# A residual rebuilt by tokens on GpSimd, and one layout for the maxima of two sets of heads, in an audio tower

## The edit

The residual `x` in `x + o` came from `zres`, a copy of the feature-major `x`, by a product with the identity that opened the accumulation of the output product. Now GpSimd computes it by tokens from the stream `resid` and the mean and inverse root that VectorE noted in the first attention, adds the bias `bo`, and VectorE adds the result to the output product. The maxima of the two pairs of heads of a group (`n`) had a [128 x 124] block each and were turned in two sets of four; now they lie in different columns of one block and are turned together, and VectorE picks the rows of a set by a column of constants that is 1 on its rows and 0 elsewhere.

```diff
-C_ID, C_BLK, C_NEG, C_REV = 0, 128, 624, 632
+C_ID, C_BLK, C_NEG, C_SET, C_REV = 0, 128, 624, 625, 632
...
@@ -140,11 +140,12 @@
         ln_r = sb("ln_r", [128, NT])
         ln_t = sb("ln_t", [128, NT])
         ln_out = sb("ln_out", [R, NT, D])
-        mx2 = [sb(f"mx2_{i}", [R, NT, 2, 128]) for i in range(2)]
+        mx2 = [sb(f"mx2_{i}", [R, NT, 128]) for i in range(2)]
         mx1 = sb("mx1", [R, 128])
 
         val2 = sb("val2", [R, NT, H2, 32])
-        zres = sb("zres", [128, S])
+        z_mean = sb("z_mean", [R, B, NT])
+        z_root = sb("z_root", [R, B, NT])
         o_tok = sb("o_tok", [R, NT, D])
         picks = sb("picks", [R, NT + 1, NE])
         w2a = sb("w2a", [128, P_END])
...
@@ -195,6 +196,7 @@
         rden2 = sb("rden2", [R, NT * 4], ctx=a2)
         o_feat = sb("o_feat", [128, S], ctx=a2)
         u = sb("u", [R, NT, D], ctx=a2)
+        z_tok = sb("z_tok", [R, NT, D], ctx=a2)
         tc = sb("tc", [128, S], ctx=a2)
         lg = sb("lg", [R, NT, NE], ctx=a2)
         lmax = sb("lmax", [R, NT], ctx=a2)
@@ -259,6 +261,7 @@
             "v_made", "v_kept", "s_made", "max_done", "max_turned", "max_kept", "st_made", "exp_done"))
         pads_zero, seg_made, seg_kept, head_mixed, lt_made, h2_kept, z2_ready, z2_turned, z2_kept = (sem(n) for n in (
             "pads_zero", "seg_made", "seg_kept", "head_mixed", "lt_made", "h2_kept", "z2_ready", "z2_turned", "z2_kept"))
+        z_noted = sem("z_noted")
         w2_split, z2_split, zc_ready, zres_ready, zeroed = (sem(n) for n in (
             "w2_split", "z2_split", "zc_ready", "zres_ready", "zeroed"))
         p2_made, p2_less, xh_done, xl_done, xq_made, xk_made, q2_done, k2_done, qf_done, v2_made, v2_kept, k2_zero = (
@@ -657,9 +660,8 @@
                 m = b * G2 + g + 1
                 pe.wait_ge(max2_done, 8 * m + 8)
                 pair_free(pe, b, g, "turn")
-                for n in range(2):
-                    for t in range(NT):
-                        mm = pe.transpose(bank2(g, "turn")[:, n, t * R:(t + 1) * R], mx2[1 - g][:, t, n, :], ident[0:R, 0:R])
+                for t in range(NT):
+                    mm = pe.transpose(bank2(g, "turn")[:, 0, t * R:(t + 1) * R], mx2[1 - g][:, t, :], ident[0:R, 0:R])
                 mm.then_inc(max2_turned, 1)
 
             def score_unit(b, g, i):
@@ -711,15 +713,13 @@
 
             def out_product(b):
                 pe.wait_ge(of_kept, b + 1)
-                pe.wait_ge(zres_ready, b + 1)
                 if not isinstance(b, int) or b < B - 2:
                     pe.wait_ge(xl_done, 2 * b + 5)
                 else:
                     pe.wait_ge(rank_kept, b)
                 for t in range(NT):
                     tok = slice(t * R, (t + 1) * R)
-                    pe.matmul(tiles(pm)[:, t, :], zres[:, tok], ident, start=True, stop=False)
-                    mm = pe.matmul(tiles(pm)[:, t, :], o_feat[:, tok], w2a[:, P_WO:P_WO + D], start=False, stop=True)
+                    mm = pe.matmul(tiles(pm)[:, t, :], o_feat[:, tok], w2a[:, P_WO:P_WO + D], start=True, stop=True)
                 mm.then_inc(wo_made, 1)
 
             def turn_t(b):
@@ -1203,6 +1203,10 @@
                 dve.tensor_tensor(rb, rb, py[0:R, :], ALU.add).then_inc(h2_kept, 1)
                 dve.wait_ge(h2_kept, b + 1)
                 layer_norm(resid[:, bass.ds(b, 1), :].rearrange("p a (t n) -> p (a t) n", t=NT)).then_inc(z2_ready, 1)
+                hold(dve)
+                dve.tensor_copy(z_mean[:, bass.ds(b, 1), :].rearrange("p a t -> p (a t)"), ln_mv[:, :, 0])
+                hold(dve)
+                dve.tensor_copy(z_root[:, bass.ds(b, 1), :].rearrange("p a t -> p (a t)"), ln_r[0:R, :]).then_inc(z_noted, 1)
 
             def row1(b, first):
                 for h in range(H1):
@@ -1264,14 +1268,17 @@
 
                 t, n = unit(i)
                 dve.wait_ge(s2_made, 8 * (m + 1) + i + 1)
-                dve.tensor_reduce(mx2[1 - g][:, t, n, 32 + t:32 + t + 65:64], bank2(g, "max", i)[0:R, :, 0:S], AX.X,
+                dve.tensor_reduce(mx2[1 - g][:, t, 32 + 4 * n + t:32 + 4 * n + t + 65:64], bank2(g, "max", i)[0:R, :, 0:S], AX.X,
                                   ALU.max).then_inc(max2_done, 1)
 
             def keep_max2(m, g):
 
                 dve.wait_ge(max2_turned, m + 2)
-                dve.tensor_tensor(q2f[1 - g][:, :, :], q2[1 - g][:, :, :].bitcast(F32), bank2(g, "turn")[:, :, 0:S],
-                                  ALU.add).then_inc(qf_done, 1)
+                for n in range(2):
+                    last = dve.scalar_tensor_tensor(out=q2f[1 - g][:, n, :], in0=bank2(g, "turn")[:, 0, 0:S],
+                                                    scalar=cst[:, C_SET + n:C_SET + n + 1],
+                                                    in1=q2[1 - g][:, n, :].bitcast(F32), op0=ALU.mult, op1=ALU.add)
+                last.then_inc(qf_done, 1)
 
             def norm_o(m, g):
 
@@ -1286,7 +1293,8 @@
 
             def add_bias(b):
                 dve.wait_ge(wo_made, b + 1)
-                dve.tensor_tensor(u[:, :, :], tiles(pm), row(Q_BO), ALU.add).then_inc(u_done, 1)
+                dve.wait_ge(zres_ready, b + 1)
+                dve.tensor_tensor(u[:, :, :], tiles(pm), z_tok[:, :, :], ALU.add).then_inc(u_done, 1)
 
             def norm_u(b):
                 dve.wait_ge(u_done, b + 1)
@@ -1522,10 +1530,23 @@
                 pool.tensor_copy(zc[:, :], feat_b(b)).then_inc(zc_ready, 1)
 
             def keep_zres(b):
+
+                def each(a):
+                    return a[:, bass.ds(b, 1), :].rearrange("p a t -> p (a t)").unsqueeze(2).broadcast_to([R, NT, D])
+
                 if not isinstance(b, int) or b:
-                    pool.wait_ge(wo_made, b)
+                    pool.wait_ge(u_done, b)
                 hold(pool)
-                pool.tensor_copy(zres[:, :], feat_b(b)).then_inc(zres_ready, 1)
+                step.did(pool.tensor_tensor(z_tok[:, :, :], resid[:, bass.ds(b, 1), :].rearrange("p a (t n) -> p (a t) n", t=NT),
+                                            each(z_mean), ALU.subtract))
+                step.wait()
+                hold(pool)
+                step.did(pool.tensor_tensor(z_tok[:, :, :], z_tok[:, :, :], each(z_root), ALU.mult))
+                step.wait()
+                hold(pool)
+                pool.tensor_tensor(z_tok[:, :, :], z_tok[:, :, :], rows[:, Q_BO:Q_BO + D].unsqueeze(1).broadcast_to([R, NT, D]),
+                                   ALU.add).then_inc(zres_ready, 1)
+                pool.wait_ge(zres_ready, b + 1)
 
             def scale_t(b):
                 pool.wait_ge(ln3_done, b + 1)
@@ -1559,6 +1580,7 @@
             step.wait()
             pool.sem_inc(k2_zero, 2)
             pool.wait_ge(d_rows, 16)
+            pool.wait_ge(z_noted, B)
             split_z(0)
             keep_z(0)
 
@@ -1581,7 +1603,7 @@
             row2(0, False, False)
             row2(1, True, False)
             with pool.Fori(2, B - 1) as b:
-                step.loop(b - 2, 2)
+                step.loop(b - 2, 4)
                 row2(b, True, True)
                 step.end(B - 3)
             row2(B - 1, True, True, last=True)
@@ -1665,7 +1687,9 @@
     consts[:, C_ID:C_ID + 128] = np.eye(128)
     for t in range(NT):
         consts[p % 32 == t, C_BLK + t * R:C_BLK + (t + 1) * R] = -1.0
-    consts[:, C_NEG] = -(p % 64 // 4 == 8).astype(f32)
+    consts[:, C_NEG] = -(p % 64 // 8 == 4).astype(f32)
+    for n in range(2):
+        consts[:, C_SET + n] = p % 64 // 4 == 8 + n
     consts[:, C_REV:C_UP] = np.tile(NE - np.arange(NE), NT)
     consts[:R, C_UP:C_ONES] = np.triu(np.ones((R, R)), 1)
     consts[:, C_ONES:C_TOKEN] = 1.0
```

## What the kernel has to compute

```python
# x = layernorm(h): 16 x 496 tokens of 128 features, h = the stream after the first attention
q = (x @ Wq + bq).reshape(b, s, H, HD)
k = (x @ Wk + bk).reshape(b, s, H, HD)
v = (x @ Wv + bv).reshape(b, s, H, HD)
scores = jnp.einsum('bqhd,bkhd->bhqk', q, k) / jnp.sqrt(jnp.float32(HD))
attn = jax.nn.softmax(scores, axis=-1)
o = jnp.einsum('bhqk,bkhd->bqhd', attn, v).reshape(b, s, d) @ Wo + bo
h = _layernorm(x + o, ln1_g, ln1_b)
t = h.reshape(b * s, d)
probs = jax.nn.softmax(t @ gate_W + gate_b, axis=-1)
idx = jnp.argmax(probs, axis=-1)
...
```

## Where the time went without the edit

| | |
|---|---|
| time, median | 2327.22 us |
| profiled execution, its own time | 2332.26 us |
| its span | 2329.9 us |
| TensorE busy | 2136.8 us (92%) |
| VectorE busy | 1493.1 us (64%) |
| ScalarE busy | 1170.8 us (50%) |
| GpSimd busy | 338.8 us (15%) |
| chain that ended last | TensorE 81%, VectorE 11%, issue 5%, ScalarE 2% |
| 1200 to 1400 us (first attention), TensorE busy in each 100 us | 99.13, 97.68 us |
| 1500 to 2100 us (second attention), in each 100 us: TensorE | 88.74 to 90.43 us |
| the same: VectorE, ScalarE, GpSimd | 66.92 to 71.61, 59.55 to 64.17, 22.98 to 28.91 us |
| the same: granted clock | 1.00, and 0.98 in the last 100 us |

### Its profile

How to read it: one execution, slowest core, us unless ns; L and a number is a source line. 1 busy time by engine, 2 the same in 40 slices (tenths; PEclk the granted TensorE clock), 3 DMA queues, 4 the chain that set the end, 5 groups by cost and what they waited for, 6 DMA issues and landing times.

```text
span 2329.9 us, 40030 instructions
## 1 busy us (share of the span) xinstructions
PE 2136.8 (92%) x13433; PEld 1716.4 (74%) x13433; DVE 1493.1 (64%) x3600; ACT 1170.8 (50%) x1644; POOL 338.8 (15%) x495
## 2 busy tenths in 40 slices
PE   8689999999999999999999996989989989984797
PEld 3368988988898889888988884555555555552797
DVE  1467766676677667767766664667667677673343
ACT  2444544454445445544544443665665666652353
POOL 0000000000000000000000001122222222222354
PEclk9769999999999999999999997999999999996899
DMA  4000000000000000000000000000000000001784
GB/s 126 0 1 1 1 0 0 0 0 0 0 0 0 0 0 0 0 0 0 0 0 0 0 0 1 1 10 18 9 9 17 9 10 16 9 15 53 240 266 144
DMA packets 25717, 55.71 MB, mean 24 GB/s; under 512 B 10198, under 2 KB 10204, under 8 KB 25552
## 3 DMA queue, kind: packets, MB, share of 16 engines
q1 hardware_dynamic: 13392, 41.82, 5.8%
q0 software_dynamic: 11712, 12.37, 2.0%
q10 hardware_dynamic: 576, 1.06, 0.1%
HBM read 40.49 MB, written 15.68 MB: 24 GB/s over the span
## 4 chain that ended last, share of the span: by engine, by line
PE 81%; DVE 11%; issue 5%; ACT 2%; POOL 1%; DMA 1%; DVEq 0%; POOLq 0%; SPq 0%; ACTq 0%
PE ps L543 23%; PE ps L516 5%; PE ps L554 5%; PE ps L695 5%; PE ps L530 5%; PE ps L531 4%; DVE mx L1267 4%; PE ps L652 4%; PE ps L489 3%; PE ps L841 3%; PE ps L451 3%; PE ps L850 3%; PE ps L672 3%; PE ps L491 3%; PE ps L490 3%
## 5 line engine op out<-in xcount | busy, mean ns | idle before, releaser
L543 PE MATMUL ps<-val,prob 124*128 124x129 f32 x4864 | 606.0, 275 | 0.2 <-ACT prob L924 0.2
L543 PEld LDWEIGHTS ps<-val,prob 124*128 124x128 f32 x4864 | 592.0, 192 | 18.4 <-ACT prob L924 0.4
L1267 DVE TENSOR_REDUCE mx<-ps 124x2 f32<-124x992 f32 x256 | 301.5, 1191 | 144.3 <-PE ps L652 138.7
L924 ACT ACTIVATE prob<-ps 124x992 f32<-124x992 f32 x256 | 243.4, 998 | 252.1 <-PE ps L531 252.1
L1213 DVE TENSOR_REDUCE mx<-ps 124x2 f32<-124x992 f32 x256 | 293.0, 1186 | 100.1 <-PE ps L516 100.0
L981 ACT ACTIVATE prob<-ps 124x992 f32<-124x992 f32 x256 | 254.9, 998 | 140.7 <-PE ps L672 136.6
L1479 POOL MEMSET prob<- 124x64 f32 (+6 forms) x224 | 70.0, 313 | 1308.3 <-PE ps L523 1293.4
L1188 DVE TENSOR_SCALAR mixed<-ps,rden 128x16 f32<-128x16 f32 (+7 forms) x944 | 209.3, 332 | 6.6
L530 PE MATMUL ps<-xb,yb 68*124 68x496 f32 x512 | 210.9, 412 | 0.8 <-DVE xb L1194 0.8
L672 PE MATMUL ps<-q2f,k 128*124 128x496 f32 x512 | 170.2, 415 | 33.3 <-DVE mx L1267 31.6
L531 PE MATMUL ps<-xa,ya 128*124 128x496 f32 x512 | 199.6, 390 | 0.0
(11 more groups left out here) (177 smaller groups left out, 3256.8 us busy)
## 6 DMA issues: line engine op xcount, KB each, us to landing
we<-in_moe_w SPq DMA_DIRECT2D x39, 578.0 KB, 4.8
xr<-routed SPq DMA_DIRECT2D x39, 258.0 KB, 3.7
toks<-in_xt SPq DMA_DIRECT2D x4, 750.0 KB, 9.9
routed<-pad SPq DMA_DIRECT2D x5, 258.0 KB, 4.4
out<-y,xr POOLq DMA_INDIRECT x78
routed<-pad ACTq DMA_DIRECT2D x4, 258.0 KB, 4.4
mixed<-in_att_w SPq DMA_DIRECT2D x1, 1024.0 KB, 19.4
routed<-pay,place_i POOLq DMA_INDIRECT x64, 4.2
```

Source lines behind the costliest of these rows:

```text
L543: mm = pe.matmul(bank[:, at:at + D + 1], prob[h % 2][:, t, col:col + 128], val[:, t, h, :], start=opens and t == 0, stop=closes and t == N ...
L924: act.activation(prob[h % 2][:, 2 * half:2 * half + 2, offset(h):offset(h) + S], sc[0:R, 2 * half:2 * half + 2, 0:S], ACT.Exp, scale=1.0 / ...
L1267: dve.tensor_reduce(mx2[1 - g][:, t, n, 32 + t:32 + t + 65:64], bank2(g, "max", i)[0:R, :, 0:S], AX.X, ALU.max).then_inc(max2_done, 1)
```

## Measured

Run time went down by 1.1%.

The kernel after took 2302.77 us (four runs, 2299.71 to 2303.86), the kernel before in the same comparison 2327.06 us: a ratio of 0.9891, with a 95% interval of 0.9874 to 0.9908. That is 24.3 us less, between 21 and 29 us by the interval. The prediction was 2300 us, in a range of 2294 to 2312.

The account below looks back on a forecast made before the run. TensorE was taken to bound the second attention. Savings of 16 x 0.83 + 31 x 0.47 = 27.9 us, with 1 us given back, gave 2327.2 - 27 = 2300 us, range 2294 to 2312.

Parts of the forecast that it names:

- TensorE sets the pace of this stage: Second attention, 16 rows of 43.3 us: TensorE busy 89 to 90 of every 100 us, no idle time before the mix.
- The milder rival: Second attention: VectorE's maxima absorb some of the gain; no size and no chance of its own given.
- Eight passes less in the output product, 0.83 us: Second attention, TensorE: dropping the eight passes that add zres, half of 1.66 us, saves 0.83 us in each of 16 rows.
- Four turns less, 0.47 us for each group: Second attention, TensorE: four of eight turns of maxima (0.94 us) remain, saving 0.47 us, counted 31 times.
- The sum in two halves costs VectorE 0.1 to 0.2 us and stays hidden: VectorE beside the mix: the 1.19 us sum becomes two half-size operations, hidden by 0.61 us idle before the next maximum.
- GpSimd's work is off the path: Second attention: some 3.2 us more GpSimd work in each row, with over 5 us to spare before the next row's projection.
- Its rival: GpSimd's 3.2 us reach TensorE in each of 15 rows, adding 48 us for 2348 us; slower was given 0.03.
- Small copies in the first attention, 1 us in all: First attention, TensorE 97 to 99% busy: two tiny VectorE copies for each row, allowed 1 us for all.

## Afterwards

### Why the prediction was right

The main cause of the 24.3 us (2327.06 to 2302.77 us, ratio 0.9891) is work taken off TensorE in the second attention, where TensorE goes through its sequence with few waits, so what it no longer issues is gained nearly in full. Each of the 16 inputs (a row) has one output product and two groups of heads. The eight identity passes that added the residual in the output product are worth 0.88 us, and four of eight turns of maxima 0.43 us for each group. With only the turns halved the kernel took 2317.6 us against 2328.14 us; with only the residual moved to GpSimd, 2312.4 us; and with both a row, from one mix of values to the same mix of the next row, went from 43.37 to 41.67 us.

Point by point:

- *TensorE sets the pace of this stage, so savings between the units and ahead of the mix are on the path.* Right. The waits that were there (1.39 us for VectorE's counts, 0.4 to 0.6 us for its maxima) kept their length in the kernel after; none of the gain turned into a longer wait. The milder rival, that VectorE's maxima absorb some of the gain, fails: between 1500 and 1800 us the shifted scores waited for them 34 times for 14.3 us in all before, 36 times for 15.2 us with only the residual moved and 38 times for 16.0 us in the kernel after, 0.42 us each time. The waits are more because more units fit into the window, and none is longer than 0.6 us.
- *Eight passes less in the output product, 0.83 us.* The measured size is 0.87 us in the timeline (1.66 to 0.79 us) and 0.88 us from mix to mix. So this term was 5% too small. In the last row the granted clock over the product was 0.56 before and 0.62 after, near the lower level, and the product's length, up to VectorE's use of it, fell from 3.47 to 1.75 us. Of these 1.7 us 0.8 us were given back at once: from that use to the end of GpSimd's two operations behind the layer norm it took 9.43 us in place of 8.59. Half of it is GpSimd, which began 0.64 us after the layer norm in place of 0.21 us, as it now waited for its own stores of the row before. The other half is a small VectorE operation of the layer norm (`ln_r<-ln_v`), which took 0.59 us in place of 0.17 beside GpSimd's indirect DMA instruction.
- *Four turns less, 0.47 us for each group.* The size for one set was 10% too large: four turns take 0.52 us, more than half of 0.94, and the gain is 0.42 to 0.43 us, so 13.8 us over all of them in place of 14.6. There are 32 sets of turns, not 31 (256 turns before, 128 after).
- *The sum in two halves costs VectorE 0.1 to 0.2 us and stays hidden.* Right: 1.37 us in place of 1.19, and 0.43 us of idle time remain behind it.
- *GpSimd's work is off the path.* Right, and shown: without the rebuild the kernel took 2302.8 us, the same time. The prediction had 3.2 us more in each row and over 5 us to spare; from GpSimd's first operation of the row to the end of the split it is 3.6 us more (6.66 to 10.25 us), with 7.3 us to spare. Its rival, that this work reaches TensorE, comes true only with more work than that room holds: with the rebuild done four times over the projection waited 5.92 us in each row and the kernel took 2391.3 us.
- *Small copies in the first attention, 1 us in all.* Not visible. From the start of ScalarE's first table load to the first mix it was 1435.1 us before and 1434.5 us after. That includes two sets of turns, worth 0.9 us, so some 0.2 us may be the copies, which one profile of each kernel can't tell from nothing.

The Trainium skill, page "GPSIMD Engine Reference", section "8. Key points", says that GpSimd shares its SBUF interfaces with VectorE and contends with VectorE instructions in a two-port mode or with two SBUF inputs. The trace agrees on two inputs: VectorE's subtraction `lg<-lg,lmax`, which reads two SBUF tiles, took 0.19 us before and without the rebuild and 0.53 us (mean of 12) beside GpSimd's cast. It cost no time, because VectorE was idle soon after. The layer norm's `ln_r<-ln_v` reads one SBUF tile and was held too; no run here shows in which mode it ran.

The whole kernel's difference by terms as measured (32 x 0.43, 15 x 0.88, and 0.9 net of the last row) is 27.9 us. The prediction's sum had the same 27.9 us before its allowance for the copies, but by luck: the turns were 0.8 us too large over the whole kernel and the residual 0.8 us too small. The measured difference is 24.3 us, between 21 and 29 by the interval, so 27.9 us is not excluded. The missing 3.6 us of the medians aren't settled. The two profiled executions differ by 29.1 us (2332.26 and 2303.12 us), of which 26.6 us lie between the first and the last mix; that of the kernel before took 5.2 us more than its median. Single profiles differ by nearly as much outside the stage: the first table load began at 18.1 to 20.8 us in the six profiles, and in the kernel after, at 20.80 us, it had waited for the constants to land.

### What to carry to other kernels

Where an engine goes through a fixed sequence with hardly a wait, a saving is the difference between start times in the timeline, from the first removed instruction to the next kept one, times the number of repeats; the table of busy times, in which overlapping instructions count once, gives other numbers (31.1 us less on TensorE, where 27.9 us come from start times and 24.3 us from the medians). An addition done by an identity matmul is worth moving to an idle engine, if its inputs are there early: here 3.4 us of GpSimd's work replaced 0.87 us of TensorE's and cost nothing, since it had 7.3 us to spare. Measure that room before filling it, because beyond it TensorE pays twice, in the wait and in the clock after it.

### What the runs showed of the hardware

- With the rebuild done four times over, TensorE was idle for 5.92 us, up to 1670.81 us. Its granted clock was 1.00 up to 1668 us, 0.51 in the microsecond behind that and 0.50 from 1669 to 1674 us, the lower of its levels of 1.2 and 2.4 GHz, and 1.00 again from 1675 us, after TensorE had worked without a pause since the projection's start. A pair of score matmuls took 1.03 us at the low level and 0.61 us at the high one. It cost 1.6 us between the projection and the next mix, on top of 4.55 us of delay.
- A VectorE operation of 32 elements in each partition, with two inputs from SBUF, was held until GpSimd's operation ended: 0.54 us to 1636.31, GpSimd's cast to 1636.27. With the rebuild four times over the same operation took 0.90 us, to 1657.87, beside a GpSimd operation that ended at 1657.82. A reduce with one input kept its 0.19 us there (from 1658.13 us, inside a GpSimd operation from 1658.00 to 1659.04).
- One operation with one SBUF input was held as well, in the last row of the kernel after: `ln_r<-ln_v`, 4 integers in each partition, took 0.59 us in place of 0.17, to 2101.21, beside GpSimd's indirect DMA instruction that ended at 2101.24.
- GpSimd's operations with two inputs on 512 elements in each partition took 1.27 us where the second input changed from element to element, and 1.04 us where it was one value for every 128 elements.
